# Mixer and LSTM on one core: base sums moved in the start-up, another order in two mixer steps, TensorE's loop in passes of 512 steps, and another last output

## The diff under test

In the start-up, two of the three base sums of the first block's output layer are issued before the wait for the b1 factor and its product `all_vm(0)`. In the mixer, the step whose third half is the first of another kind (MID0 or OUT0) issues that half first. TensorE's loop has 16 blocks to a pass, two passes, and its head is given another slot. The last block's output is summed and turned on VectorE in tiles of its own, scaled on ScalarE, and stored by SyncE and ScalarE, one half each.

```diff
@@ start-up, TensorE
                 tile(11)
+                pe.wait_ge(mid_ok, 2 * KC)
+                for B in range(2):
+                    out_base(mix_out(10 + B), 0, B)
                 pe.wait_ge(fac_ok, added(3 * KC))
-                pe.wait_ge(mid_ok, 2 * KC)
                 all_vm(0)
                 tile(12)
                 all_vm(1)
                 tile(13)
                 pe.wait_ge(vm_ok, 2)
-                for B in range(KC - 1):
-                    out_base(mix_out(10 + B), 0, B)
+                out_base(mix_out(12), 0, 2)
                 for e in range(14, WT):
                     tile(e)
@@ constants
-        MIX_END, HEAD = 32, 220
+        MIX_END, HEAD, PE_BLOCKS = 32, 168, 16
@@ stores
+        def store_end(engine, tt):
+            for q in range(KC):
+                engine.dma_start(out_v[NBLK - 1, q, :, BPT * tt:BPT * (tt + 1)],
+                                 y_end[tt][32 * q:32 * q + 32].rearrange("p (b j) -> p b j", b=BPT)).then_inc(st_end[tt], 16)
@@ SyncE, after its loop
-                for tt in range(TT):
-                    store_y(NBLK, tt)
+                sp.wait_ge(end_ok, 1)
+                store_end(sp, 0)
...
-                sp.wait_ge(st_y, 16 * NB * (NBLK + 1))
+                sp.wait_ge(st_y, 16 * NB * NBLK)
+                sp.wait_ge(st_end[0], 16 * KC)
@@ GpSimd, after its loop
-                for i in range(KC):
-                    y_sum(NBLK, 0, i, NBLK * TB)
-                    y_scale(NBLK, i)
@@ TensorE, mixer
-                    for i in range(HALVES_A_STEP * s, HALVES_A_STEP * (s + 1)):
+                    halves = list(range(HALVES_A_STEP * s, HALVES_A_STEP * (s + 1)))
+                    if halves[-1] in (MID0, OUT0):
+                        halves = halves[-1:] + halves[:-1]
+                    for i in halves:
@@ TensorE, loop
-                with nc.Fori(0, NBLK // XS, engines=[mybir.EngineType.PE], hint_back_edge=True,
+                with nc.Fori(0, NBLK // PE_BLOCKS, engines=[mybir.EngineType.PE], hint_back_edge=True,
                              head_slot={mybir.EngineType.PE: HEAD}) as r:
-                    for blk in range(XS):
-                        n = XS * r + blk
+                    for blk in range(PE_BLOCKS):
+                        n = PE_BLOCKS * r + blk
@@ ScalarE, after its loop
+                for tt in range(TT):
+                    act.wait_ge(end_turned, 2 * tt + 2)
+                    nc.scalar.activation(y_end[tt], y_end[tt], ACT.Copy, scale=1.0 / H_SCALE).then_inc(end_ok, 1)
+                act.wait_ge(end_ok, 2)
+                store_end(act, 1)
+                act.wait_ge(st_end[1], 16 * KC)
@@ VectorE, after its loop
+                for half in range(2):
+                    dve.wait_ge(h32_ok[half], NBLK * TB)
                 for i in range(KC):
-                    turn_y(NBLK, i)
+                    nc.vector.tensor_tensor(y_last[:, i]..., hs[...], x2s[...], ALU.add).then_inc(sum_ok, 1)
+                for i in range(KC):
+                    dve.wait_ge(sum_ok, i + 1)
+                    nc.vector.transpose(y_end[i // 2][...], y_last[:, i]...).then_inc(end_turned, 1)
```

More of the change, by code:

```diff
@@ L655, in lowrank_mixer_then_lstm @@
         y_n = [take(P, D) for _ in range(TT)]
+        y_last = take(P, KC, 2 * P)
+        y_end = [take(P, D) for _ in range(TT)]
         h_st = sb("h_st", [P, 4, KC, 4 * NB], F16)
@@ L690, in lowrank_mixer_then_lstm @@
         st_y = sem("st_y")
+        sum_ok = sem("sum_ok")
+        end_turned = sem("end_turned")
+        end_ok = sem("end_ok")
+        st_end = pair("st_end")
         z_bank = banks[0:2]
@@ L1217, in _ @@
                             h_rest(1, pos, (s + 1) % 4, t)
+                for half in range(2):
+                    dve.wait_ge(h32_ok[half], NBLK * TB)
                 for i in range(KC):
-                    turn_y(NBLK, i)
+                    nc.vector.tensor_tensor(
+                        y_last[:, i].rearrange("p (b c t) -> p b c t", b=2, c=KC),
+                        hs[:, TB:2 * TB, :, 2 * i:2 * i + 2].rearrange("p t c b -> p b c t"),
+                        x2s[:, (XS - 1) * KC:XS * KC, :].rearrange("p c (t b) -> p b c t", b=NB)[:, 2 * i:2 * i + 2],
+                        ALU.add).then_inc(sum_ok, 1)
+                for i in range(KC):
+                    dve.wait_ge(sum_ok, i + 1)
+                    nc.vector.transpose(
+                        y_end[i // 2][:, 2 * P * (i % 2):2 * P * (i % 2 + 1)].rearrange("p (b r c) -> p b c r", b=2, c=KC),
+                        y_last[:, i].rearrange("p (b c t) -> p b c t", b=2, c=KC)).then_inc(end_turned, 1)
 _INS = ['x', 'cond_1024', 'L0_cond_base_up', 'L0_cond_base_down', 'L0_cond_ln_gamma', 'L0_cond_ln_beta',
```

## The computation

```python
# x: (8, 1024, 512); cond_1024: (8, 512)
def mixer(x, ada_emb, base_up, base_down, ln_gamma, ln_beta, W1, bias1, W2, bias2):
    ...
    h = gelu((layernorm(ada_emb) * ln_gamma + ln_beta) @ W1 + bias1)   # 512 wide
    w = h @ W2 + bias2
    a1, b1, a2, b2 = [t.reshape(B, D, 8) for t in split(w, 4, axis=-1)]
    u = einsum('btd,bdr->btr', x, a2)
    mid = gelu(einsum('btd,dl->btl', x, base_down) + einsum('btr,blr->btl', u, b2))
    v = einsum('blr,btl->btr', b1, mid)
    return x + einsum('btl,kl->btk', mid, base_up) + einsum('bkr,btr->btk', a1, v)

x = x + mixer(x, cond_1024, ...)
xz = einsum('ntd,dk->ntk', x, Wx) + b
def step(carry, xz_t):                        # 1,024 steps, one after another
    prev_h, prev_c = carry
    ai, af, ao, ag = split(xz_t + prev_h @ Wh, 4, axis=1)
    next_c = sigmoid(af) * prev_c + sigmoid(ai) * tanh(ag)
    next_h = sigmoid(ao) * tanh(next_c)
    return ((next_h, next_c), next_h)
return x + swapaxes(scan(step, (h0, c0), xz), 0, 1)   # h0 = cond_1024, c0 = 0
```

## Where the time went without the edit

| | us |
|---|---|
| device time, median of 3 runs | 3938.51 (3937.73 to 3938.76) |
| the profiled execution, its own time | 3936.87 |
| its span | 3933.9 |
| TensorE busy | 3851.7 (98%) |
| VectorE busy | 3008.0 (76%) |
| ScalarE busy | 1771.4 (45%) |
| GpSimd busy | 273.9 (7%) |
| a usual step (L910 begins at 184.96, in the next step at 188.62) | 3.66 |
| first step's L910 begins at | 155.70 |
| last step's L910 begins at | 3913.18 |

### Its profile

How to read it: one execution, slowest core, us unless ns; L and a number is a source line. 1 busy time by engine, 2 the same in 40 slices (tenths; PEclk the granted TensorE clock), 3 DMA queues, 4 the chain that set the end, 5 groups by cost and what they waited for, 6 DMA issues and landing times.

```text
span 3933.9 us, 182398 instructions
## 1 busy us (share of the span) xinstructions
PE 3851.7 (98%) x74592; PEld 2739.0 (70%) x74592; DVE 3008.0 (76%) x15209; ACT 1771.4 (45%) x8362; POOL 273.9 (7%) x284
## 2 busy tenths in 40 slices
PE   6999999999999999999999999999999999999998
PEld 4577777777777777777767777777777777777775
DVE  4777777777777777777777777777777777777776
ACT  1344444444444444444444444444444444444443
POOL 0000000000000000000000000000000000000001
PEclk8999999999999999999999999999999999999999
DMA  9411111111111111111111111111111111111111
GB/s 373 146 26 31 30 32 31 30 28 29 30 33 30 30 31 27 29 32 32 27 33 27 27 33 32 27 32 27 28 31 33 29 30 27 30 29 32 32 28 29
DMA packets 139938, 162.35 MB, mean 41 GB/s; under 512 B 24248, under 2 KB 94904, under 8 KB 137968
## 3 DMA queue, kind: packets, MB, share of 16 engines
q1 hardware_dynamic: 138384, 149.57, 14.0%
q10 hardware_dynamic: 704, 1.12, 0.1%
q0 software_dynamic: 32, 0.07, 0.0%
HBM read 65.13 MB, written 17.30 MB: 21 GB/s over the span
## 4 chain that ended last, share of the span: by engine, by line
PE 86%; DVE 5%; ACT 4%; issue 1%; POOL 0%; ACTq 0%; POOLq 0%; DVEq 0%
PE bank L910 47%; PE bank L899 23%; PE bank L840 6%; PE bank L871 6%; DVE zt L1098 2%; ACT bank L998 2%; PE bank L845 1%; PE bank L876 1%; ACT gt L1012 1%; DVE z L1104 1%; DVE arena L1132 1%; DVE parts L1110 1%; ACT os L1017 1%; DVE h_st L1140 1%; PE bank L930 0%
## 5 line engine op out<-in xcount | busy, mean ns | idle before, releaser
L910 PE MATMUL bank<-wh_hi,h_st 128*32 128x256 f16 x32768 | 1866.2, 274 | 21.1 <-DVE h_st L1140 6.8
L910 PE MATMUL bank<-wh_lo,h_st 128*32 128x256 f16 x32768 | 1856.3, 273 | 4.5 <-issue 4.5
L1012 ACT ACTIVATE gt<-z 128x64 f32<-128x64 f32 x2048 | 512.3, 250 | 2023.1 <-DVE z L1104 2023.1
L1098 DVE STREAM_TRANSPOSE zt<-bank 128x256 f32<-128x256 f32 x2048 | 921.3, 450 | 351.7 <-PE bank L910 348.2
L899 PE MATMUL bank<-wx_m,arena 128*128 128x512 f32 x2056 | 1156.0, 644 | 0.5 <-issue 0.5
L910 PEld LDWEIGHTS bank<-wh_hi,h_st 128*32 128x32 f16 x32768 | 870.8, 96 | 306.3 <-DVE h_st L1140 210.2
L998 ACT ACTIVATE bank<-arena,turn_mask 128x256 f32<-128x256 f32 x2050 | 943.1, 460 | 17.0 <-DVE arena L1182 17.0
L910 PEld LDWEIGHTS bank<-wh_lo,h_st 128*32 128x32 f16 x32768 | 879.1, 97 | 13.2
L1110 DVE SCALAR_TENSOR_TENSOR parts<-gt 128x32 f32<-128x32 f32 x2048 | 392.6, 192 | 243.7 <-ACT gt L1012 243.7
L1104 DVE TENSOR_TENSOR z<-zt 128x64 f32<-128x64 f32 x2048 | 458.4, 224 | 35.2
L1125 DVE TENSOR_TENSOR h_st<-os,tc 128x16 f16<-128x16 f32 x2048 | 355.8, 174 | 160.3 <-ACT tc L1023 160.3
(11 more groups left out here) (126 smaller groups left out, 1486.9 us busy)
## 6 DMA issues: line engine op xcount, KB each, us to landing
arena<-arena SPq DMA_DIRECT2D x1040, 64.0 KB, 2.0
arena<-in_L_cond_W_dram SPq DMA_DIRECT2D x16, 2048.0 KB, 13.5
arena<-in_x_dram SPq DMA_DIRECT2D x144, 128.0 KB, 3.2
out_dram<-arena SPq DMA_DIRECT2D x264, 64.0 KB, 1.7
wx_m<-in_L_cond_Wh_dram SPq DMA_DIRECT2D x4, 1024.0 KB, 17.9
arena<-in_L_cond_Wx_dram SPq DMA_DIRECT2D x4, 1024.0 KB, 10.4
arena<-in_L_cond_W_dram SPq DMA_DIRECT2D x1, 1024.0 KB, 6.3
arena<-in_L_cond_base_up_dram SPq DMA_DIRECT2D x1, 1024.0 KB, 8.9
```

What stands on the lines that cost most here:

```text
L910: mm = nc.tensor.matmul(z_bank[n_half][32 * q:32 * q + 4 * NB, 0:256], h_st[:, parity, kb, :], wh_v[part][:, kb, :, q, 64 * n_half:64 * n_ ...
L1012: nc.scalar.activation(gt[half][:, 0:8, :], z[half][:], ACT.Tanh, scale=gate_s).then_inc(gt_ok[half], 1)
L1098: nc.vector.transpose(zt[half][:].rearrange("p a b -> p (a b)"), z_bank[half][:, 0:256]).then_inc(zt_ok[half], 1)
```

## Forecast, written ahead of the run

TensorE, busy for 98% of the span, was taken to bound the loop, with other work setting the time at both ends. Savings of 7.0, 6.0, 3.5 and 2.0 us sum to 18.5 us, giving 3920.0 us, between 3914.5 and 3927.0.

## Timing with the edit

About level: a run takes 0.45% less time than it did.

The changed kernel takes 3919.27 us (median of 5 runs, 3917.67 to 3922.80) against 3937.73 us for the kernel before, timed beside it (5 runs, 3935.77 to 3938.76). The ratio is 0.9955, with a 95% interval of 0.9943 to 0.9968: 18.5 us less, about half a per cent.

The account below looks back on a forecast made before the run.

Parts of the forecast that it names:

- the last output: End of kernel: 12.7 us of sums, scalings and transposes through one tile become about 5.7 us, saving 7.0 us.
- the jumps back of TensorE's loop: TensorE's loop: a step with a jump lasts 1.0 us over usual; one jump instead of seven saves 6.0 us.
- the mixer's order: Mixer: narrow matmuls ahead of the first wide one cost 0.12 us, the next step returns half; 64 steps bring 3.5 us.
- the start-up: Before 104.33 TensorE idles 4.87 us; two base sums, 3.6 us, fit there, but only 2.0 us are counted.
- The strongest way to the other side: TensorE's loop: straight code of 512 steps runs out of instructions, ending at 3947 us; slower by over 0.2% given 0.02.
- The 27 stalls of 1.0 us: New instruction stalls in the straight code of 512 steps, which would outweigh all savings and end at 3947 us.

## Looking back

### Why the prediction was right

The time forecast was 3920.0 us with a range of 3914.5 to 3927.0, and 3919.27 us was measured. The four terms were 7.0 us for the last output, 6.0 for the jumps back of TensorE's loop, 3.5 for the mixer's order and 2.0 for the start-up; they measured 7.9, 6.0, 1.9 to 2.8, and about 1.0 us. The last output and the jumps came out about as large as argued, the two small terms were too large, and the errors went against each other. That the forecast is met within 1 us is luck in part: the four as measured in the profiled executions give 16.8 us, the medians differ by 18.5 us, and for the jumps the reason was not the one given.

**The main cause** is two stretches in which TensorE was kept from its work, or had none: the last output, worth 7.9 us, and the stalls at the jumps from the end of a pass back to the head of TensorE's loop, worth 6.0 us. With the new last output alone the kernel took 3929.91 us against 3936.75 us, and the stretch from the last h to the end went from 16.7 to 8.7 us, as in the full change. With the slot of the loop's head alone moved to 20, the kernel took 3931.63 us against 3937.09 us, and the seven jumps cost 0.1 us in place of 6.4 us.

**The last output.** The prediction priced four sums and four transposes on VectorE at 0.63 us each with one scaling behind them, 5.7 us in place of 12.7 us. They took 4.84 us: four sums 2.27 us, four transposes 1.99 us and the last scaling 0.63 us. Before, each of four pieces passed from GpSimd (a sum of 1.09 us, a scaling of 0.85 us) to VectorE (0.63 us) and back through one tile, so that nothing overlapped. The scaling of the first piece:

```profile
3918.69 0.85 POOL L797 TENSOR_SCALAR arena<-arena 128x256 f32<-128x256 f32 x1 [0.20 <-POOL arena L787]
```

The tiles of their own and the faster engines came in together, and no run parts them. By an estimate from these rows the four sums and scalings alone make 4 × (1.09 + 0.85) = 7.8 us on GpSimd, so that new tiles without the other engines would not have come down to 4.84 us. The stretch from the end of the last arithmetic to the end of the span, which the prediction left alone, stayed: 3.8 us before, 3.7 us after. So the stores, now split over two queues, are not what shortened the end.

**The jumps.** The prediction counted six jumps fewer at 1.0 us each. The size was right, 6.0 us, but the reason, that a jump has a price and there are fewer of them, was not the whole of it, and in this the hit was luck. The price depends on where the head of the loop and the jump lie in blocks of 256 instructions; a slot is a place in such a block, and a border is where the next block begins:

| head's slot, blocks to a pass | jump's slot, worked out | instructions from the head to the border | cost of a jump, us |
|---|---|---|---|
| 220, 4 (before, and three runs more) | 155 | 36 | 0.67 to 1.48 |
| 168, 4 | 103 | 88 | 2.9 to 3.6 |
| 220, 16 | 207 | 36 | 1.29 |
| 168, 16 (the change) | 155 | 88 | 0.29, and 0.01 in another run |
| 20, 4 | 211 | 236 | 0.02 |

When the border comes 36 instructions after the head, TensorE stops there with nothing to wait for that the profile shows: in the step from 625.04 the seventh matmul of the recurrence ended at 625.44 and the next began at 626.20.

```profile
626.20 0.27 PE L910 MATMUL bank<-wh_lo,h_st 128*32 128x256 f16 x1 [0.76 <-issue]
```

The stop moved by 52 instructions when the head was moved by 52 slots, so it is taken for a wait for the next block of instructions. In the changed kernel TensorE resumed at 2032.32. Counted from the first matmul of the step in which the jump falls (623.31 and 2029.33), work resumes after 2.9 and 3.0 us; over all 28 jumps in the four traces with the head at 220 and the short pass it is 2.6 to 3.4 us. So the next block seems to arrive at about the same time in both; in the second the engine has 52 more instructions to do until then. When the jump itself comes early in its block, at slot 103, TensorE waits ahead of its first matmul (15.0 us in seven waits); that the head's block isn't there yet is the likely reason, seen in one run. After four of these seven waits the granted clock fell to 0.50, so that a jump cost 2.9 to 3.6 us, more than its stop. Moving the slot to 168 and keeping the short pass made the kernel 16 us slower, 3953.09 us; the longer pass with the old slot gave 5.0 us; the two together 6.0 us. So the slot and the length of the pass have to be judged together, and the prediction gave the slot no price at all. A slot of 20 with the seven jumps gives nearly as much as the longer pass and the other slot do.

The Trainium skill, Runtime: NRT & Kernel Launch, section Instruction fetch mechanics, says that instructions are refilled in 16 KiB blocks of 256 and that a taken branch to a block outside the present window stalls. The trace agrees with the block's size (9.67 MB in 590 packets of the instruction queue are 16.4 KB each) and with the stall; that this is a reason to unroll it does not bear out for every loop, since with the head at slot 20 the seven taken branches cost 0.12 us together.

**The strongest way to the other side**, that 512 steps of straight code run out of instructions on the way, did not come: with the longer pass alone no step away from the jump was longer than before. The 27 stalls of 1.0 us by which it was priced are given without a working.

**The mixer's order.** The prediction took 0.12 us of excess for each of 64 steps, gave half back and came to 3.5 us. This is a term whose size was off. The 0.12 us of the step begun at 159.31 were read from the chain of waits, which has the next recurrence begin at 163.09, where the wide matmuls end; in the timeline its first matmul begins at 163.02, so that the excess is 0.05 us, and the next step, from 163.02 to 166.68, gives nothing back. Halving made up for most of the misreading. Measured from mark to mark the 64 steps cost 3.0 us in all, and 2.8 us of them went both with the order alone and in the full change. Of the full change's loop only 1.9 us are left beside the jumps, since its other steps came out longer by 0.9 us together, about 0.001 us each; the cause of that is open.

**The start-up.** The prediction saw 3.6 us of base sums fit into an idle stretch of 4.87 us, and counted 2.0 us for it since other work follows close behind. They fit: the wait shrank to 1.28 us. About 1.0 us was left of it at the loop's start: from the W2 tiles just ahead of the moved sums to the end of the start-up it took 53.15 and 53.73 us in two runs with the sums moved, and 54.08 to 54.68 us in six without. The wait moved to the last tile of W2, whose load was issued 3.1 us earlier (106.8 against 109.9) but took 10.5 us to land, where it took 10.0 us before, and TensorE could begin on it only at 117.35, after 3.54 us of idling. TensorE then ran at a lower clock, and the same 32 matmuls that take 1.91 us at the full clock took 3.56 us, which ate 1.65 us of what had been won. What the transfer itself waits for is not settled. The DMA engines were busy all the time there (a share of 1.01 and 1.02 between 100 and 122 us in the changed kernel), which speaks for the transfers as the limit; but the one run that was to show it, with three quarters of Wx not loaded, changed the rate of the transfers too (166 GB/s in place of 426 between 118 and 122 us) and brought the tile 4.1 us later.

### What to carry to other kernels

At the end of a kernel nothing hides a chain, so give the last piece of work tiles of its own and the engine that does it fastest, even where the same work, off the path, may stay on a slower one. A stall with no releaser in the first step of a loop's pass can be a matter of where the head and the jump lie in the stream of instructions, as here: change the slot of the head and look again, before unrolling, and look again after every change of the loop's length. When an idle stretch is filled, ask which transfer the engine meets next, and at what clock it will run after that wait.

### What the runs showed of the hardware

The cost of a jump back ran from 0.02 us (head at slot 20, jump at 211) to 2.9 to 3.6 us (head at 168, jump at 103) with the same instructions in the loop, by the placement alone. Part of the latter was clock: after four of those seven stops, of 1.9 to 2.2 us each, the granted clock fell to 0.50.

The granted clock of TensorE followed its idle time in the start-up. Windows of the kernel before, then of the changed one (busy times of the engines, then the granted clock, the DMA share and GB/s):

```profile
100.00:107.00 7.00, 2.67 (x16) 1.05 (x20) 4.85 (x12) 4.55 (x3) 0.19 (x1) 0.74 1.01 348
107.00:114.00 7.00, 7.00 (x74) 3.23 (x67) 6.77 (x14) 0.00 (x0) 0.00 (x0) 0.78 0.95 331
```

```profile
100.00:107.00 7.00, 5.72 (x56) 3.42 (x56) 5.74 (x14) 4.06 (x2) 0.00 (x0) 1.00 1.01 363
107.00:114.00 7.00, 6.49 (x80) 3.20 (x76) 6.97 (x15) 0.00 (x0) 0.00 (x0) 1.00 1.01 386
```

Before, the clock fell to half, 1.2 of 2.4 GHz, for part of both stretches (means of 0.74 and 0.78), the first of which holds most of its 4.87 us without work, and eight matmuls of the b1 product took 1.97 us; with the wait filled the clock stayed full there and they took 1.08 us. In the changed kernel it fell later, to a mean of 0.66 between 118 and 122 us, after the wait for the last tile. So an idle stretch cost TensorE more than its own length, and filling one moved that cost to the next.

Loading 32 of 128 partitions in place of all moved a quarter of the bytes of Wx and yet let the rate around it fall, between 118 and 122 us, from 426 to 166 GB/s, with the DMA engines still busy for 0.80 of the time.
